# A four-layer graph network: filler matmuls between the steps of the first layer, a shorter opening run of them, gate parts in four banks

**Trace summary.** How to read it: one execution, slowest core, us unless ns; L and a number is a source line. 1 busy time by engine, 2 the same in 40 slices (tenths; PEclk the granted TensorE clock), 3 DMA queues, 4 the chain that set the end, 5 groups by cost and what they waited for, 6 DMA issues and landing times.

```text
span 215.0 us, 2658 instructions
## 1 busy us (share of the span) xinstructions
PE 148.4 (69%) x941; PEld 98.5 (46%) x941; DVE 120.2 (56%) x369; ACT 55.2 (26%) x124; POOL 54.6 (25%) x111
## 2 busy tenths in 40 slices
PE   3925569973756629868999989769999947962000
PEld 1314446263646517544586647422546436961000
DVE  7089773038393470467565388543212263798993
ACT  4098111000400100213561391532343422000000
POOL 6038777064687373011002001000000000001021
PEclk9965555555665856988999999979999997998555
DMA  5821121001112021000000000000000000000001
GB/s 186 268 61 49 38 52 49 12 24 32 41 41 49 24 49 41 0 0 0 0 3 0 0 0 0 3 2 0 0 3 0 0 0 3 0 0 0 2 0 49
DMA packets 5731, 5.81 MB, mean 27 GB/s; under 512 B 1619, under 2 KB 4438, under 8 KB 5718
## 3 DMA queue, kind: packets, MB, share of 16 engines
q0 software_dynamic: 1280, 2.62, 5.3%
q1 hardware_dynamic: 4438, 3.02, 4.8%
HBM read 5.38 MB, written 0.26 MB: 26 GB/s over the span
## 4 chain that ended last, share of the span: by engine, by line
PE 53%; DVE 33%; ACT 6%; issue 4%; POOL 1%; POOLq 0%; DVEq 0%; ACTq 0%
PE bank L1379 7%; PE bank L1120 5%; PE bank L1172 5%; PE bank L1388 5%; PE bank L1161 4%; PE bank L1397 3%; DVE hot_col L427 3%; PE bank L1184 3%; DVE u L854 2%; DVE by_edge L448 2%; PE bank L1407 2%; PE bank L1185 2%; PE bank L1310 2%; DVE by_edge L439 2%; DVE lists L402 2%
## 5 line engine op out<-in xcount | busy, mean ns | idle before, releaser
L349 POOL DMA_INDIRECT by_edge<-in_L_gnn_edge_table_dram,edge_at x40 | 43.6, 1091 | 35.2 <-DVE edge_at L433 24.9
L358 POOL TENSOR_TENSOR rstd<-var_eps,half_neg 128x2 f32<-128x2 f32 (+2 forms) x10 | 7.5, 752 | 120.9 <-DVE var_eps L624 120.8
L1172 PE MATMUL bank<-by_edge 128*128 128x128 f32 x80 | 16.8, 376 | 12.3 <-DVE by_edge L448 5.9
L1172 PEld LDWEIGHTS bank<-by_edge 128*128 128x128 f32 x80 | 14.6, 273 | 12.9 <-issue 11.0
L802 DVE TENSOR_TENSOR lists<-bank,lists 128x512 f32<-128x512 f32 x10 | 6.9, 691 | 22.1 <-ACT lists L1082 22.1
L1120 PE MATMUL bank<-keep,ones 128*128 128x512 f16 x58 | 16.5, 444 | 3.8 <-DVE squares L393 3.8
L427 DVE TENSOR_TENSOR hot_col<-bank,place 128x512 bf16<-128x512 f32 x10 | 6.9, 688 | 20.3 <-PE bank L1141 20.3
L1161 PE MATMUL bank<-early,hot_col 128*128 128x128 bf16 x120 | 14.6, 310 | 1.5 <-DVE early L461 1.5
L1161 PEld LDWEIGHTS bank<-early,hot_col 128*128 128x128 bf16 x120 | 13.0, 147 | 1.9 <-DVE early L461 1.5
L1407 PE MATMUL bank<-arena,by_edge 128*128 128x136 f32 x80 | 10.4, 282 | 3.2 <-DVE arena L830 3.2
L947 ACT ACTIVATE near<-place,centre 128x128 f16<-128x128 f16 (+3 forms) x17 | 8.1, 534 | 16.5 <-DVE centre L410 10.4
(11 more groups left out here) (216 smaller groups left out, 286.0 us busy)
## 6 DMA issues: line engine op xcount, KB each, us to landing
A<-in_adj_dram SPq DMA_DIRECT2D x4, 256.0 KB, 3.4
by_edge<-in_L_gnn_edge_table_dram,edge_at POOLq DMA_INDIRECT x40, 2.7
x<-in_x_dram SPq DMA_DIRECT2D x1, 256.0 KB, 5.1
early<-in_x_t_dram SPq DMA_DIRECT2D x1, 256.0 KB, 4.2
out_dram<-u SPq DMA_DIRECT2D x2, 128.0 KB, 1.8
early<-in_L_gnn_w_hh_dram SPq DMA_DIRECT2D x1, 192.0 KB, 4.4
early<-in_L_gnn_w_ih_dram SPq DMA_DIRECT2D x1, 192.0 KB, 5.2
w<-in_L_gnn_W_dram SPq DMA_DIRECT2D x2, 64.0 KB
```

The costliest lines, as they stand in the source:

```text
L349: G.indirect_dma_start(out=t_edge[:, k, c, :], out_offset=None, in_=edge_table, in_offset=bass.IndirectOffsetOnAxis(ap=edge_at[:, k, c:c + ...
L358: G.tensor_tensor(rstd[:, a:b], var_eps[:, a:b], half_neg[:, a:b], ALU.pow).then_inc(S("rstd_ready"), 1)
L1172: last = MM(bank[:, AGG, a * P:(a + 1) * P], t_edge[:, k, c, :], to_row[:, k, c, :], start=False, stop=False, skip_group_check=True)
```

**Timings so far.**

| | before |
|---|---|
| time, median of 3 runs | 218.49 us (215.75 to 220.65) |
| profiled execution: time, span | 216.81 us, 215.0 us |
| mean granted TensorE clock | 0.784 |
| PE busy | 148.4 us, 69% of the span |
| DVE busy | 120.2 us, 56% |
| ACT / POOL busy | 55.2 us / 54.6 us |
| chain that ended last, by engine | PE 53%, DVE 33%, ACT 6%, issue 4% |

**Reference program.**

```python
def _L0_gnn_ref(node_features, adjacency_matrix, edge_table, w_ih, w_hh, b_ih, b_hh):
    T = edge_table.reshape(n, n, h)
    adj = adjacency_matrix.astype(node_features.dtype)
    agg = jnp.einsum('ij,jh,ijh->ih', adj, node_features, T)
    gi = agg @ w_ih.T + b_ih
    gh = node_features @ w_hh.T + b_hh
    ir, iz, in_ = jnp.split(gi, 3, axis=-1)
    hr, hz, hn = jnp.split(gh, 3, axis=-1)
    r = jax.nn.sigmoid(ir + hr)
    z = jax.nn.sigmoid(iz + hz)
    nn_ = jnp.tanh(in_ + r * hn)
    return (1.0 - z) * nn_ + z * node_features

x = _layernorm(x + _L0_gnn_ref(x, adj, ...), axis=-1)
# then: softmax attention with two dense layers, GAT, GATv2 with four heads
```

**Change tried.** The sixteen constant matmuls at the start become four. Eight constant matmuls (FILL) stand ahead of `sum_rows(k - 2)` in each strip of the loop, and eight ahead of the last `sum_rows`. The gate parts of the four tiles get banks 6, 7, 1 and 2, and `hidden_gates` is issued at other places. The row marks go to bank 0. One part of the control computation on VectorE comes a strip earlier and the rest a strip later; `weight_products` comes a strip later and TensorE waits for its copies there.

```diff
+    FILL = 8
...
-        AGG, ROWS, XROWS, SMALL, GATES = 0, (1, 2), (3, 4), 5, (6, 7)
+        AGG, ROWS, XROWS, SMALL, GATES, MARKS = 0, (1, 2), (3, 4), 5, (6, 7, 1, 2), 0
...
-                if k == 4:
+                if k == 3:
+                    odd_flag()
+                if k == 5:
                     control()
-                if k == 5:
                     penalties()
...
-            for k in range(3, 8):
+            for k in range(3, 9):
                 nearness(k)
             act.wait_ge(S("weights_done"), 1)
...
-            for k in range(8, U):
-                nearness(k)
+            nearness(U - 1)
...
-            keep_warm(16, 7)
+            keep_warm(4, 7)
...
             def hidden_gates(t):
...
-                if t >= 2:
-                    pe.wait_ge(S("cand_arg"), t - 1)
-                g = GATES[t % 2]
+                if t == 2:
+                    pe.wait_ge(S("to_row_ready"), U)
+                g = GATES[t]
...
             def mark_rows():
                 pe.wait_ge(S("marks_ready"), 6)
-                MM(bank[:, ROWS[0], :], ones16[:, :], zero16[:, :], start=True, stop=False, skip_group_check=True)
+                pe.wait_ge(S("agg_taken"), T)
+                MM(bank[:, MARKS, :], ones16[:, :], zero16[:, :], start=True, stop=False, skip_group_check=True)
...
+                keep_warm(FILL, 7 if k < 7 else SMALL)
                 sum_rows(k - 2)
                 x_rows(k)
-                if k == 3:
-                    hidden_gates(0)
-                    hidden_gates(1)
                 if k == 4:
                     control()
                 if k == 5:
+                    hidden_gates(0)
+                if k == 6:
                     weight_products()
+                    pe.wait_ge(S("weights_ready"), 1)
                 if k == 7:
                     gates(0)
+                if k == 8:
+                    hidden_gates(1)
                 if k == 9:
-                    hidden_gates(2)
                     gates(1)
+            hidden_gates(2)
+            hidden_gates(3)
             sum_rows(U - 2)
-            hidden_gates(3)
             gates(2)
+            keep_warm(FILL, SMALL)
             sum_rows(U - 1)
             gates(3)
             mark_rows()
...
                     pe.wait_ge(S("x_ready"), (n - 1) * T + t + 1)
+                    if n == 1 and t == 2:
+                        pe.wait_ge(S("cand_arg"), T)
...
-            keep_warm(8, 0)
-            pe.wait_ge(S("weights_ready"), 1)
+            keep_warm(8, 4)
             transpose_x(1)
+            pe.wait_ge(S("marked"), 1)
             MM(bank[:, 0, :], w_qk[:, :], xt[:, :], start=True, stop=True).then_inc(S("q_done"), 1)
-            pe.wait_ge(S("marked"), 1)
```

More of the change, by code:

```diff
@@ L461, in x_remainder, with odd_flag @@
                 V.tensor_tensor(dst, src, xp[:, n, :, :], ALU.subtract).then_inc(S("x_rest_ready"), 1)
-            def control():
+            def odd_flag():
                 dve.wait_ge(S("odd_summed"), T)
@@ L468, in control @@
                 V.tensor_scalar(odd16[:, :], flag[:, 1:2], 1.0, None, ALU.min).then_inc(S("odd_ready"), 1)
+            def control():
                 dve.wait_ge(S("odds_done"), 1)
@@ L966, in gate_tanh @@
                 act.wait_ge(S("gates_ready"), t + 1)
-                Sc.activation(rz[:, t, :], bank[:, GATES[t % 2], 0:2 * H], ACT.Tanh, scale=0.5).then_inc(S("rz_tanh"), 1)
+                Sc.activation(rz[:, t, :], bank[:, GATES[t], 0:2 * H], ACT.Tanh, scale=0.5).then_inc(S("rz_tanh"), 1)
             def cand_tanh(t):
@@ L998, in _ @@
             act.wait_ge(S("rows_marked"), 1)
-            Sc.copy(row_mark[:, :], bank[:, ROWS[0], :]).then_inc(S("marked"), 1)
+            Sc.copy(row_mark[:, :], bank[:, MARKS, :]).then_inc(S("marked"), 1)
             act.wait_ge(S("control_ready"), 1)
@@ L1219, in mark_rows @@
                     for n, (a, b, c0, w) in enumerate(parts):
-                        last = MM(bank[q:q + 32, ROWS[0], c0 * P:(c0 + w) * P], mark[:, n % 2, k // 4, :],
+                        last = MM(bank[q:q + 32, MARKS, c0 * P:(c0 + w) * P], mark[:, n % 2, k // 4, :],
                                   hot_row[:, k, c0 * P:(c0 + w) * P], start=False, stop=False, skip_group_check=True)
```

**Effect.** The kernel now needs 7.1% less time.

| | before | after |
|---|---|---|
| time, median of 10 runs each | 216.33 us (213.96 to 220.65) | 200.76 us (198.09 to 202.43) |
| ratio, with 95% interval | | 0.929 (0.923 to 0.935) |
| profiled execution: time, span | 216.81 us, 215.0 us | 202.11 us, 200.2 us |
| mean granted clock | 0.784 | 0.922 |
| DVE busy | 120.2 us | 120.5 us |

The kernel is 15.6 us faster, 7.1%.

A forecast was written before the change was run, and what follows sets the result against it. The prediction took the first layer as bound by TensorE and VectorE taking turns on the chain of waits, at clock 0.50. Terms -4.8 + 10 - 15 - 5 + 1.5 gave about -13 us: 205 us, range 195 to 214.

The forecast's parts named there:

- Twelve opening matmuls: Kernel start: removing twelve of sixteen warming matmuls, 0.40 us each, takes 4.8 us off the chain, and what follows shifts.
- Fillers 1.2 us over the idle gap: Each of eight strips: eight fillers cost about 2.2 us against a 1.0 us idle gap, adding 10 us in all.
- Sums, x rows and ranks halve: First-layer strips: the clock rises soon after strip 2 and mostly stays, saving 1.8 us a strip, 15 us in all.
- Hidden gates and gate parts: Hidden gates (7.2 us in front of strip 4) and later gate parts halve too, saving about 5 us.
- The new wait for the small weights: TensorE's new wait for the small weights was to cost about 1.5 us.
- The strongest case against: Clock stays at 0.50, fillers cost 17 us against 4.8 us saved: 231 us; slower by over 2% had chance 0.08.

**Why the prediction was right.**

I predicted 205 us (195 to 214) and faster; 200.8 us were measured, 15.6 us under the kernel before, where about 13 us were forecast, from a time before of 218.5 us that ten runs put at 216.3 us. The largest single cause is the clock that the fillers hold up. The changed kernel without its fillers took 208.5 us, so they give 7.7 us net, half of the gain; with fillers of the same number and length but of one row in place of 128 it took 222.5 us, slower than the kernel before (ratio 1.023, 1.011 to 1.035), with TensorE busy 9.2 of 10 us at a granted clock of 0.51 to 0.64 in the last two strips of the loop. With whole fillers the clock was up from strip 3 to the end of the layer and a strip's sums took 0.89 us in place of 2.04 us.

The rest splits so: the kernel before with four opening matmuls alone took 213.1 us, 3.3 us less; the parts that were moved account for what lies between that and the 208.5 us without fillers, 4.6 us. The three add up to 15.6 us because each is the difference from the kernel next to it. Of the 4.6 us, 1.7 us are the control work, by TensorE's wait for the column compare of strip 5 (2.51 us against 0.79 us in the traces of these two kernels); how the rest splits is not shown.

Term by term, between the traces of before and after, on the way to the end of the first layer:

- Twelve opening matmuls at 0.40 us, 4.8 us off. Measured: strip 2 starts 4.1 us earlier. The size was a little high, since the last of the sixteen had raised the clock for the matmuls right behind them; the first `zero16` matmul took 0.22 us on the chain before and 0.43 us after. That early clock was gone by 14 us in the kernel before, long before the strips that could use it (the stretch from 14 to 16 us reads 0.50), and sixteen matmuls put back into the changed kernel left its strip 2 at half speed and its median 2.4 us higher, with runs that overlap those of the changed kernel.
- Fillers 1.2 us over the idle gap in eight strips, 10 us. This term was mis-sized. Eight take 1.75 us on the chain at full clock and not 2.2 us (the eight from which that price was read stood in a stretch with a mean clock of 0.73, 96 to 100 us), 0.77 us over the gap of 0.98 us. In strip 9 the time from the find to the sums is 3.17 us with fillers and without, since VectorE takes the last sums then, so there they were free. In strip 6 they are off the chain too (next lines). By contrast strip 2's ran at half clock, 3.44 us, 2.5 us over. Four strips at 0.77 us, 2.5 us for strip 2, 0.9 us for strip 7 and 0.3 us for the last sums make about 6.8 us.
- Sums, x rows and ranks halve, 15 us. Measured from the start of a strip's sums to the end of its x rows, added over strips 2 to 9: 24.6 us before, 13.9 us after; without strip 6 22.4 us and 12.3 us, and about 1 us for the ranks: 11 us. The step that was wrong is that all strips were taken to be at half clock and on the chain before: the sums of strips 6 and 8 took only 1.13 us and 1.16 us, and strip 6's are off the chain.
- Hidden gates and gate parts, 5 us. On the chain the first two hidden gates fell from 7.2 us to 3.8 us, the first gate parts by 0.7 us, and what stands behind strip 9's x rows by 1.0 us without its fillers: 5.1 us. The last hidden gates (1.9 us) were off the chain before and are on it now; that is in the 1.0 us.
- The new wait for the small weights, 1.5 us lost. This step was wrong. The three products of the small weights took 1.18 us on the chain in strip 5 before. With the wait they take 1.37 us now, but in strip 6, where VectorE ends last, so they cost nothing there: 1.2 us gained.
- Not priced: the control work. Before, TensorE waited 2.30 us for the column compare of strip 5; now it waits 0.79 us as in other strips, and the flag one strip earlier adds 0.06 us to strip 4's wait. A gain of 1.5 us.

That strip 6 is VectorE's in both kernels is read from the chain of waits, first before, then after (start us, us, what):

```profile
59.89 1.14 DVE arena L597
...
61.95 0.90 DVE empty_diag L503 x4
...
63.41 0.61 DVE hot_col L427
```

```profile
45.44 1.23 DVE arena L602
...
47.59 0.90 DVE empty_diag L507 x4
...
49.05 0.61 DVE hot_col L428
```

No matmul of strip 6 behind its find is on it. From the ranks of strip 6 to the find of strip 7 the kernel took 7.3 us before and 7.2 us after, at full clock.

These terms come to -4.1 + 6.8 - 11 - 5.1 - 1.2 - 1.5 = -16.1 us; the layer ends 16.6 us earlier, so 0.5 us are in none of them. Of the 16.6 us, 1.8 us are lost again in the later layers of the profiled execution, where the clock fell in other places (0.84 against 0.93 over the same work). With the same fillers and sixteen opening matmuls the later layers took 112.9 us, less than the 114.5 us of the kernel before, so the loss belongs to that execution and not to the fillers. That the forecast of 13 us came near 15.6 us is in part luck: the gain from faster sums and x rows was set 4 us too high, the fillers' price 3 us too high, and the wait and the control work together 4 us too low.

The strongest case against, that the clock stays at 0.50 and the kernel takes 231 us, is what the one-row fillers nearly made: 222.5 us. It was softer than 231 us for two reasons: that figure leaves out the moved parts, 4.6 us, and the clock did go up for parts of strips 4 to 8 all the same (the one-row fillers of strips 4 and 5 took 1.90 us and not 3.59 us).

The Trainium skill, in "TensorE: Matmul & The Clock Gate", section "What's actually happening", says that half rate is the default state and that activity releases the throttle, judged by how busy the array has been. The trace agrees that it came up under whole fillers, in strip 2; the one-row fillers, with TensorE busy 9.2 of 10 us at a clock of 0.51, show that busy time as the profile counts it did not by itself keep it up.

**What to carry to other kernels.**

Where TensorE waits a little in every round and the clock rows say 0.50, dummy matmuls in the wait can pay although they are longer than it: here eight of them, 1.75 us in a gap of 0.98 us, gave 7.7 us net, and four, which just fit, had a median of 204.1 us and spread more, though their fastest run, 200.0 us, was as fast. These filled the array; matmuls of one row in the same places made the kernel 21.7 us slower, and nothing between one row and 128 was run. They need a PSUM bank that nobody reads at that time. The price to set against them is what they cost when the clock does not rise: 2.5 us over the gap in strip 2. Before adding to them, look which engine ends last in each round: in strip 6, where it was VectorE, faster matmuls gave nothing. And an opening run of them was worth nothing here, since the work behind it did not keep the clock up: twelve fewer made the kernel before 3.3 us faster.

**What the runs showed of the hardware.**

A matmul of one row takes the time of a whole one: eight took 3.59 us at half speed and 1.90 us at full speed, whole ones 3.57 us and 1.89 us. But it did not hold the clock: in all eight strips the sums right behind eight of them ran at half speed (1.94 to 2.08 us), in two of them although the eight had run at full speed. The kernel before had a stretch of this kind: from 31.6 us to 42.5 us TensorE had no pause, 4.0 us of it bias matmuls of one row, and the clock stayed at 0.50.

The granted clock of the profile reads 1.00 at the start of every trace and can be wrong there. In the changed kernel it is 1.00 throughout the first layer, but the fillers of strip 2 took 0.43 us each at 20 us and 0.22 us each from strip 3 on. The durations tell the speed; so the mean of 0.922 is above what TensorE had. Without fillers it reads 1.00 up to 44 us, while the eight sum matmuls of strips 2 to 5 took 2.04 or 2.05 us each time. The Trainium skill ("TensorE: Matmul & The Clock Gate", section "Seeing it yourself") warns that the clock events of a trace have been seen to be unreliable; these rows agree.
